# A selective scan in which TensorE forms nine of the 32 products u times B

## The chip, the cores and the metric

The kernel runs on the eight NeuronCores of one Trainium2 chip. Each core computes 256 of the 2048 tokens; no data pass between cores. The time is the device time of the slowest core in microseconds. Each core has five engines that run their own queues in order and meet only at semaphores: TensorE (PE), VectorE (DVE), ScalarE (ACT), GpSimd (POOL) and SyncE (SP), which here issues the DMAs.

## The reference

Four sublayers follow each other on x of shape (4, 512, 256): a Mamba-like layer, a mixture of eight experts, a chunked state-space layer, and the experts again. The change touches the first. Cut to what matters:

```python
h = rmsnorm(x);  xc, z = split(h @ in_proj_w.T)
xc = silu(causal_conv(xc))                       # 4 taps, 256 x 256 each
delta, Bm, Cm = split(xc @ x_proj_w.T)           # 64 | 16 | 16
delta = softplus(delta @ dt_proj_w.T + dt_proj_b)
deltaA = exp(delta[..., None] * A)               # 16 states n
BX = (delta * xc)[..., None] * Bm[:, :, None, :] # u times B, u = delta * xc
hs[t] = deltaA[t] * hs[t-1] + BX[t]              # over 512 tokens
y = einsum('blhn,bln->blh', hs, Cm) + D * xc
out = (y * silu(z)) @ out_proj_w.T
```

## The kernel before

A core holds 512 tokens, as two halves h of 256 (the first is the prefix of the second, and set to zero by `keep` where there is none). Channels lie on the 128 partitions in two groups k, so a tile of one half is 128x512. There are 16 states n and two halves: 32 steps, step = 16 h + n. For each step:

- PE broadcasts row n of B to all partitions, a bf16 matmul with a selector (`broadcast_B`, L1046), into one of three PSUM banks (`bx`: two of m_Bps and m_mix_bank).
- ACT forms exp(delta A), two activations of 128x256 (`decays`, L1227), six tiles deep.
- DVE multiplies the bank by u in place (`inject`, L1367), and scans each channel group over time (`scan`, L1378, two instructions), from the bank and the decays into `hs`.
- POOL multiplies hs by the broadcast C (`read_out`, L931), in the first half after a copy of the last column (L927). Both of its inputs lie in SBUF.
- PE adds the result into m_yps with an identity matmul in f32 (`accumulate`, L1056).

All lie in queues written out by hand: tables such as `front_pieces`, `ffn_pieces`, `pieces`, `between` and `after_scan` name what an engine does after step n of a half, or between the two scans of a step. PE's broadcast for step s + 2 comes before its accumulation of s - 2. The work put between belongs to the second half's front (convolutions, x_proj, dt_proj, softplus, step size), to the split of the expert weights into a high part on ACT (L272) and a low part on DVE (`split.low`, L278), and to the gate (`gate(0)`, L1388), out_proj(0) (L1080) and the first expert layer. DVE's `split.scales` (L262 to L268) prepares the factors of that split on tiny tiles; `split_bc` (L1332 to L1335) splits B and C in three bf16 parts; `softplus_in` (L1343, L1346) and `step_size` (L1351) surround ACT's softplus.

Of the kernel before, what the change touches and what calls it, by code (L numbers as in the profile page):

```python
# [698 lines left out]
def phase_mamba_ffn(nc, sems, x_res, ident, keep, keep_dram, s_keep, w, x_dram, load_later, bias, split, ssd, region, const,  # L699
# [10 lines left out]
    HT, XC, CV, Z, DBC, DT = range(6)  # L710
    WARM_UP = 10
    with ExitStack() as ctx:
# [6 lines left out]
        def sem(name):  # L719
# [42 lines left out]
        g = sb("g", [P, KD, TH])  # L762

# [16 lines left out]
        s_id = sem("ident_ready")  # L780
        s_pad = sem("conv_pad_ready")
# [26 lines left out]
        s_bx = sem("bx_ready")  # L808
        s_dA = sem("dA_ready")
# [23 lines left out]

        front_banks = ({HT: front[0][:], XC: front[1][:], CV: front[0][:], Z: yps[:].rearrange("p k t -> p (k t)"),
                        DBC: front[0][:], DT: front[1][:]},
                       {HT: Bps[:, 1].rearrange("p i t -> p (i t)"), XC: mix_bank[:],
                        CV: turn_bank[:], Z: front[1][:], DBC: front[0][:], DT: front[1][:]})
        order = [(0, HT), (0, XC), (1, HT), (0, CV), (0, DBC), (0, Z), (0, DT), (1, XC), (1, CV), (1, Z), (1, DBC), (1, DT)]

        def bank_of(h, use):  # L840
            return front_banks[h][use]
# [55 lines left out]
        def _(pool):  # L897
# [5 lines left out]
            nc.gpsimd.memset(xc[:, :, 0:CT - 1], 0.0).then_inc(s_pad, 1)  # L903
# [70 lines left out]
        def _(pe):  # L974
# [23 lines left out]
            def conv(h, m, j):  # L998
# [3 lines left out]
                if h == 0 and m == 0 and j == 0:  # L1002
                    pe.wait_ge(s_pad, 1)
                    pe.wait_ge(s_wc, 32)
# [43 lines left out]

            def accumulate(step):
# [48 lines left out]
            def add_up():  # L1098
# [15 lines left out]
            dt_proj(0)  # L1114
            in_proj(1, XC, 0, 0)
# [35 lines left out]
            ffn_pieces = {3: lambda: out_proj(0), 5: lambda: accumulate_skip(1), 6: lambda: (pe.wait_ge(split.s_step, 4), turn_pair(0)),  # L1151
# [31 lines left out]
        def _(act):  # L1183
# [36 lines left out]
            def decays(h, n):  # L1220
# [5 lines left out]
                for m in range(KD):  # L1226
# [3 lines left out]

            act.wait_ge(s_sel1, 1)
# [15 lines left out]
            pieces = {0: lambda: split.square(act, 0), 1: lambda: split.square(act, 1), 2: lambda: split.square(act, 2),  # L1247
                      3: lambda: split.square(act, 3), 4: lambda: (take_conv(1), take_z(1)), 7: lambda: take_dlow(1),
                      9: lambda: split.high(act, 0), 10: lambda: split.high(act, 1), 11: lambda: softplus(1)}
            for n in range(LEAD):  # L1250
                decays(0, n)
# [1385 lines left out]
```

## Time and profile before

| | |
|---|---|
| median of 3 runs | 240.09 us (239.27 to 241.12) |
| profiled execution | 238.19 us |
| its span on the slowest core (core 2) | 236.1 us; the others 232.8 to 235.8 |
| busy of the span | PE 83%, DVE 76%, ACT 49%, POOL 38% |

The span runs from the first to the last instruction of a core; the execution's own time also has what lies around it. Starts of instructions are in us from the start of the span. Two instructions of one engine overlap a little in the trace, so what one costs is read from its start to the next one's start.

### The profile page before, as it was taken

To read this page: it belongs to the slowest core of one execution; us is meant where nothing else is said; L and a number is where in the kernel's file an instruction comes from. 1 tells how busy PE (TensorE), PEld (TensorE's weight loads), DVE (VectorE), ACT (ScalarE), POOL (GpSimd) and SP (SyncE) were. 2 spreads that over 40 slices of the span, in tenths; PEclk is the share of its full clock that TensorE was granted. 3 is DMA by queue.
4 is the path that set the end of the run, shared out by engine and by line. 5 is a ranking of instruction groups with operands and counts; after the bars stand their busy time and mean duration, and the time that the engine had idled before them with its cause. 6 is when DMAs were issued, how large, how long until landed. Compare 5 with 4: busy or idle time off the path is not lost. (4 is left out here: it accounts for less than half of the span.)

```text
span 236.1 us, 3614 instructions; the slowest of 8 cores (232.8 to 236.1 us)
## 1 busy us (share of the span) xinstructions
PE 195.4 (83%) x1222; PEld 128.0 (54%) x1222; DVE 178.8 (76%) x413; ACT 115.8 (49%) x217; POOL 90.3 (38%) x134
## 2 busy tenths in 40 slices
PE   7489999875558397799898997879888999998981
PEld 6368776432213153434257654754777998964640
DVE  1249489999999989999889874847999756476442
ACT  8113599996359740762123453439852224424240
POOL 6234007754635443646529451302069400102111
PEclk9759999999965769999999999999999999999998
DMA  4849647302200120200000000000012121000000
GB/s 112 248 123 294 200 188 203 104 10 83 64 25 25 64 92 1 71 17 0 0 3 0 0 1 0 4 0 0 3 14 27 15 23 21 3 0 0 3 22 22
DMA packets 18588, 12.31 MB, mean 52 GB/s; under 512 B 11910, under 2 KB 17034, under 8 KB 18570
## 3 DMA queue, kind: packets, MB, share of 16 engines
q1 hardware_dynamic: 18570, 12.08, 18.2%
q8 instruction: 10, 0.16, 0.3%
q14 instruction: 8, 0.07, 0.1%
HBM read 11.25 MB, written 0.29 MB: 49 GB/s over the span
## 5 line engine op out<-in xcount | busy, mean ns | idle before, releaser
L931 POOL TENSOR_TENSOR shared_region<-shared_region,m_c_sb 128x512 f32<-128x512 f32 x31 | 39.3, 1267 | 17.4 <-DVE shared_region L1378 17.4
L1056 PE MATMUL m_yps<-shared_region,ident 128*128 128x512 f32 x64 | 37.6, 674 | 3.9 <-DVE m_g L1388 3.5
L1227 ACT ACTIVATE shared_region<-m_delta,m_a_neg 128x256 f32<-128x256 f32 x64 | 27.5, 496 | 9.4 <-DVE shared_region L1378 6.9
L1056 PEld LDWEIGHTS m_yps<-shared_region,ident 128*128 128x128 f32 x64 | 13.7, 218 | 8.4 <-issue 5.0
L1046 PE MATMUL m_Bps<-m_bc,m_sel 96*128 96x512 bf16 x22 | 9.3, 428 | 9.5 <-DVE shared_region L1378 9.5
L674 DVE SCALAR_TENSOR_TENSOR f_acc<-f_s,f_gate,f_acc 128x256 f32<-128x256 f32 x30 | 15.0, 500 | 2.5 <-ACT f_s L543 1.5
L543 ACT ACTIVATE f_s<-m_front,scale_back 128x512 f32<-128x512 f32 x12 | 8.2, 687 | 17.0 <-PE m_front L494 17.0
L1378 DVE TENSOR_TENSOR_SCAN shared_region<-shared_region,m_carry,m_Bps 128x256 f32<-128x256 f32 x22 | 15.8, 740 | 0.9
L1367 DVE TENSOR_TENSOR m_Bps<-m_u,m_Bps 128x512 f32<-128x512 f32 x22 | 14.9, 676 | 0.0
L1378 DVE TENSOR_TENSOR_SCAN shared_region<-shared_region,m_Bps 128x256 f32<-128x256 f32 x22 | 14.1, 673 | 0.8
L927 POOL COPY m_carry<-shared_region 128x2 f32<-128x2 f32 x16 | 3.0, 185 | 30.2 <-DVE shared_region L1378 30.2
L491 PE MATMUL m_front<-f_parts,f_zh 128*128 128x512 f16 x48 | 14.3, 379 | 0.0
L1046 PEld LDWEIGHTS m_Bps<-m_bc,m_sel 96*128 96x128 bf16 x22 | 2.3, 104 | 19.6 <-DVE shared_region L1378 18.7
L1818 POOL TENSOR_TENSOR s_rr<-s_ms,shared_region 128x1 f32<-128x1 f32 x2 | 1.1, 546 | 24.5 <-DVE s_ms L2503 24.5
L1006 PE MATMUL m_front<-m_xc,m_w_conv 128*128 128x256 f32 x32 | 9.6, 466 | 0.8 <-ACT m_xc L1194 0.8
L2484 DVE SCALAR_TENSOR_TENSOR s_st<-s_st,s_ecs,s_sps 128x64 f32<-128x64 f32 x32 | 6.5, 273 | 4.1 <-PE s_sps L2035 4.0
L2243 ACT ACTIVATE s_e<-s_dps 128x512 f32<-128x512 f32 x8 | 4.7, 593 | 9.0 <-PE s_dps L1996 9.0
L1996 PE MATMUL s_dps<-shared_region,s_mst 128*128 128x128 f32 x64 | 9.0, 283 | 0.2 <-DVE s_mst L2418 0.2
L491 PE MATMUL m_front<-f_parts,f_zl 128*128 128x512 f16 x24 | 9.1, 379 | 0.0
L1298 DVE BATCH_NORM_STATS2 m_stats<-x_res 128x6 f32<-128x256 f32 x4 | 1.5, 419 | 10.0 <-DMA x_res<-in_L_attn_a_x 10.0
L1006 PEld LDWEIGHTS m_front<-m_xc,m_w_conv 128*128 128x128 f32 x32 | 7.5, 242 | 2.8 <-ACT m_xc L1194 1.5
L83 ACT ACT_TABLE_LOAD x7 | 9.0, 1283 | 0.1
(405 smaller groups left out, 506.3 us busy)
## 6 DMA issues: line engine op xcount, KB each, us to landing
m_c_sb<-m_c_rows SPq DMA_DIRECT2D x8, 512.0 KB, 3.8
split_whole<-in_L_ffn_expert_w SPq DMA_DIRECT2D x8, 256.0 KB, 8.0
s_w_in<-in_L_attn_b_W_in SPq DMA_DIRECT2D x2, 656.0 KB, 7.6
m_w_conv<-in_L_attn_a_conv_w SPq DMA_DIRECT2D x1, 1024.0 KB, 9.2
x_res<-in_L_attn_a_x SPq DMA_DIRECT2D x2, 256.0 KB, 7.5
m_w_in<-in_L_attn_a_in_proj_w SPq DMA_DIRECT2D x1, 512.0 KB, 6.6
s_w_out<-in_L_attn_b_W_out SPq DMA_DIRECT2D x1, 512.0 KB, 7.2
shared_region<-s_y SPq DMA_DIRECT2D x32, 16.0 KB, 1.9
```

The lines of the kernel that those rows point to most:

```text
L83: self.nc.scalar.activation(self.out[:, self.n:self.n + 1], self.one[:], func)
L491: nc.tensor.matmul(hps, z_part[:, q, k, :], self.weights.parts[:, j, w_part, k, :], start=(k == 0 and z_part is self.zh and w_part == 0), ...
L543: nc.scalar.activation(self.s[:, q, EB * j:EB * (j + 1), :].rearrange("p e n -> p (e n)"), self.h_bank(unit), ACT.Silu, scale=self.scale.b ...
L674: ins = nc.vector.scalar_tensor_tensor(acc, self.s[:, q, e, :], gate, acc, ALU.mult, ALU.add)
L931: nc.gpsimd.tensor_tensor(hc[:, step % NHC], hs[:, step % NHS], bc_mid(c_sb[:, quad % 2, n % NCQ, :], KD), ALU.mult).then_inc(s_hc, 1)
L1006: mm = nc.tensor.matmul(bank_of(h, CV)[:, m * TH:(m + 1) * TH], w_conv[:, j, k, m * P:(m + 1) * P], xc[:, k, h * TH + j:h * TH + j + TH], ...
L1046: nc.tensor.matmul(bx[step % len(bx)], sel[:, n, :], bc_mid(bc3[:, h, :], KD), start=True, stop=True).then_inc(s_B, 1)
L1056: nc.tensor.matmul(yps[:].rearrange("p k t -> p (k t)"), ident[:], hc[:, step % NHC].rearrange("p k t -> p (k t)"), start=(n == 0), stop=( ...
L1227: ins = nc.scalar.activation(dA[:, step % NDA, m, :], delta[:, h, m, :], ACT.Exp, scale=a_neg[:, m, n:n + 1])
L1367: nc.vector.tensor_tensor(bank, u[:, h], bank, ALU.mult).then_inc(s_bx, 1)
L1378: ins = nc.vector.tensor_tensor_scan(hs[:, step % NHS, m, :], dA[:, step % NDA, m, :], bx[step % len(bx)][:, m, :], carry[:, n, m:m + 1] i ...
L1996: mm = nc.tensor.matmul(dps[:, j % 2, i, :], mst[:, m, hg * NQ:(hg + 1) * NQ, :].rearrange("p h s -> p (h s)"), tri_c[:].rearrange("p c t ...
```

## The change

For steps 8, 10, 12, 13, 14, 15, 19, 21 and 23 (`BY_PE`) PE forms the product and DVE's `inject` returns at once. Four f32 matmuls per step (two token tiles by two channel groups) multiply u, turned so that tokens lie on the partitions, by a 128x128 diagonal of B's 128 values. For this:

- PE turns B of a half (`turn_b`) and u of a half (`turn_u`) into the bank `spare`; ACT takes both to SBUF (`take_b`, `take_u`), u into g and y2.
- ACT forms the two diagonals of a step, identity times a column of turned B (`diagonal`), two slots deep, in hT. From the third on it waits for PE's product of two before.
- `split.high(act, 2)` moves from the second half's table to the first's, ahead of softplus(1).
- gate(0) moves from after step 18 to between its scans; split.low 2 from step 18 to 19, split.low 3 from 20 to 21; out_proj(0) on PE from after step 19 to after step 18.
- Two semaphores, of the identity and the convolution's pad, become one.

```diff
+    BY_PE = (8, 10, 12, 13, 14, 15, NS + 3, NS + 5, NS + 7)
...
+        u_turned = (g[:].rearrange("p k t -> p (k t)"), y2[:].rearrange("p k t -> p (k t)"))
+        b_diag = hT[:].rearrange("p i (k t) -> p i k t", k=TB)
...
+            def turn_b(h):
+
+                pe.wait_ge(s_dlow, h + 1)
+                if h == 1:
+                    pe.wait_ge(s_inj, operand(U_TURNED, 0))
+                for t in range(TB):
+                    mm = nc.tensor.matmul(bank_of(h, BT)[:, 2 * NS * t:2 * NS * (t + 1)], dlow[R:R + 2 * NS, t * P:(t + 1) * P],
+                                          ident[R:R + 2 * NS, R:R + 2 * NS], start=(t == 0), stop=(t == TB - 1),
+                                          skip_group_check=True)
+                mm.then_inc(s_full, 1)
+
+            def turn_u(h):
+
+                pe.wait_ge(s_u, h + 1)
+                pe.wait_ge(s_inj, operand(B_TURNED, h))
+                for t in range(TB):
+                    for k in range(KD):
+                        mm = nc.tensor.transpose(bank_of(h, UT)[:, t * D + k * P:t * D + (k + 1) * P],
+                                                 u[:, h, k, t * P:(t + 1) * P], ident[:])
+                mm.then_inc(s_full, 1)
+
+            def inject(step):
+
+                h, n = divmod(step, NS)
+                wait_if(pe, s_scan, step - len(bx) + 1)
+                pe.wait_ge(s_inj, operand(DIAGONAL, step))
+                bank = bx[step % len(bx)]
+                for t in range(TB):
+                    for k in range(KD):
+                        mm = nc.tensor.matmul(bank[:, k, t * P:(t + 1) * P], u_turned[h][:, t * D + k * P:t * D + (k + 1) * P],
+                                              b_diag[:, BY_PE.index(step) % 2, t, :], start=(t == 0 and k == 0),
+                                              stop=(t == TB - 1 and k == KD - 1), skip_group_check=True)
+                mm.then_inc(s_B, 1)
...
                 if step > 0 and step + 2 < 2 * NS:
-                    broadcast_B(step + 2)
+                    if step + 2 in BY_PE:
+                        inject(step + 2)
+                    else:
+                        broadcast_B(step + 2)
...
             dt_proj(0)
+            turn_b(0)
             in_proj(1, XC, 0, 0)
...
-            front_pieces = {0: lambda: convs(1, 3, 5), 1: lambda: convs(1, 5, 7), 2: lambda: convs(1, 7, 8),
+            front_pieces = {0: lambda: convs(1, 3, 5), 1: lambda: convs(1, 5, 7), 2: lambda: (convs(1, 7, 8), turn_u(0)),
                             3: lambda: (in_proj(1, Z, KD, 0), in_proj(1, Z, KD, 1)), 4: lambda: add_up(),
-                            6: lambda: x_proj(1), 8: lambda: dt_proj(1), 10: lambda: accumulate_skip(0)}
+                            6: lambda: x_proj(1), 8: lambda: (turn_b(1), dt_proj(1)), 10: lambda: accumulate_skip(0),
+                            15: lambda: turn_u(1)}
...
+            def diagonal(step):
+
+                h, n = divmod(step, NS)
+                at = BY_PE.index(step)
+                act.wait_ge(s_inj, operand(B_TURNED, h))
+                if at >= 2:
+                    act.wait_ge(s_B, BY_PE[at - 2] + 1)
+                for t in range(TB):
+                    ins = nc.scalar.activation(b_diag[:, at % 2, t, :], ident[:], ACT.Copy, scale=b_turned[:, h, t, n:n + 1])
+                ins.then_inc(s_inj, 1)
...
+                      2: lambda: split.square(act, 2), 3: lambda: (split.square(act, 3), take_u(0), diagonal(8)),
+                      4: lambda: (take_conv(1), take_z(1)), 6: lambda: diagonal(10), 7: lambda: take_dlow(1),
+                      8: lambda: diagonal(12), 9: lambda: (diagonal(13), take_b(1), split.high(act, 0)),
+                      10: lambda: (diagonal(14), split.high(act, 1)),
+                      11: lambda: (diagonal(15), split.high(act, 2), softplus(1))}
...
             def inject(step):
 
+                if step in BY_PE:
+                    return
...
-                dve.wait_ge(s_bx, step + 1)
+                dve.wait_ge(*(s_B, step + 1) if step in BY_PE else (s_bx, dve_injects(step)))
```

Three places in the queues. First DVE around steps 13 to 15. L1351 and L1358 are the step size of the second half and u; L278 is a low part of an expert weight. Before:

```order
L278 SCALAR_TENSOR_TENSOR f_parts<-split_whole,split_up,f_parts 128x1024
L1378 SCALAR_TENSOR_TENSOR shared_region<-shared_region,m_Bps 128x256
L1367 TENSOR_TENSOR m_mix_bank<-m_u,m_mix_bank 128x512
L1378 SCALAR_TENSOR_TENSOR shared_region<-shared_region,m_mix_bank 128x256
L1351 TENSOR_TENSOR m_delta<-m_delta,m_sp_in 128x512
L1358 TENSOR_TENSOR m_u<-m_delta,m_xs 128x512
L1378 SCALAR_TENSOR_TENSOR shared_region<-shared_region,m_mix_bank 128x256
L1367 TENSOR_TENSOR m_Bps<-m_u,m_Bps 128x512
L1378 SCALAR_TENSOR_TENSOR shared_region<-shared_region,m_Bps 128x256
```

With the change, from the same low part on (here L1463 is the scan, L1441 and the line ahead of it u and the step size):

```order
L278 SCALAR_TENSOR_TENSOR f_parts<-split_whole,split_up,f_parts 128x1024
L1463 SCALAR_TENSOR_TENSOR shared_region<-shared_region,m_Bps 128x256
L1463 SCALAR_TENSOR_TENSOR shared_region<-shared_region,m_mix_bank 128x256
L1434 TENSOR_TENSOR m_delta<-m_delta,m_sp_in 128x512
L1441 TENSOR_TENSOR m_u<-m_delta,m_xs 128x512
L1463 SCALAR_TENSOR_TENSOR shared_region<-shared_region,m_mix_bank 128x256
L1463 SCALAR_TENSOR_TENSOR shared_region<-shared_region,m_Bps 128x256
L278 SCALAR_TENSOR_TENSOR f_parts<-split_whole,split_up,f_parts 128x1024
L1463 SCALAR_TENSOR_TENSOR shared_region<-shared_region,m_Bps 128x256
```

The products (L1367) between scans are gone, so a scan follows the scan before it at once, and L1351 or L278 comes one product sooner after it.

Second, DVE around steps 18 and 19, before: the low part stands between the scans of 18, the gate (L1388) after them, and a product ahead of step 19.

```order
L1367 TENSOR_TENSOR m_Bps<-m_u,m_Bps 128x512
L1378 SCALAR_TENSOR_TENSOR shared_region<-shared_region,m_carry,m_Bps 128x256
L278 SCALAR_TENSOR_TENSOR f_parts<-split_whole,split_up,f_parts 128x1024
L1378 SCALAR_TENSOR_TENSOR shared_region<-shared_region,m_carry,m_Bps 128x256
L1388 TENSOR_TENSOR m_g<-m_yps,m_sz 128x512
L1367 TENSOR_TENSOR m_Bps<-m_u,m_Bps 128x512
L1378 SCALAR_TENSOR_TENSOR shared_region<-shared_region,m_carry,m_Bps 128x256 x2
```

With the change, the gate is L1473 and the scan L1463:

```order
L1452 TENSOR_TENSOR m_Bps<-m_u,m_Bps 128x512
L1463 SCALAR_TENSOR_TENSOR shared_region<-shared_region,m_carry,m_Bps 128x256
L1473 TENSOR_TENSOR m_g<-m_yps,m_sz 128x512
L1463 SCALAR_TENSOR_TENSOR shared_region<-shared_region,m_carry,m_Bps 128x256 x2
L278 SCALAR_TENSOR_TENSOR f_parts<-split_whole,split_up,f_parts 128x1024
L1463 SCALAR_TENSOR_TENSOR shared_region<-shared_region,m_carry,m_Bps 128x256
L1452 TENSOR_TENSOR m_mix_bank<-m_u,m_mix_bank 128x512
```

The gate now stands between the scans of step 18, the low part between those of step 19, and the product of step 19 is gone.

Third, PE around the same steps. Before, L1046 is the broadcast, L1056 the accumulation, L1080 out_proj(0):

```order
L1046 MATMUL m_Bps<-m_bc,m_sel 128x512
L1056 MATMUL m_yps<-shared_region,ident 128x512
L1046 MATMUL m_mix_bank<-m_bc,m_sel 128x512
L1056 MATMUL m_yps<-shared_region,ident 128x512
L1046 MATMUL m_Bps<-m_bc,m_sel 128x512
L1056 MATMUL m_yps<-shared_region,ident 128x512
L1080 MATMUL m_front<-m_w_out,m_g 128x256 x4
```

With the change, L1097 is the new product, L1109 the accumulation, L1065 the broadcast, L1133 out_proj(0):

```order
L1065 MATMUL m_Bps<-m_bc,m_sel 128x512
L1109 MATMUL m_yps<-shared_region,ident 128x512
L1097 MATMUL m_Bps<-m_hT,m_y 128x128 x4
L1109 MATMUL m_yps<-shared_region,ident 128x512
L1065 MATMUL m_mix_bank<-m_bc,m_sel 128x512
L1109 MATMUL m_yps<-shared_region,ident 128x512
L1133 MATMUL m_front<-m_w_out,m_g 128x256 x4
L1097 MATMUL m_Bps<-m_hT,m_y 128x128 x4
L1109 MATMUL m_yps<-shared_region,ident 128x512
```

The product of step 19 stands ahead of the accumulation of step 15, and out_proj(0) ahead of the product of step 21.

## Rows read from the trace of the kernel before

**Rows 1.** Windows of ten us: length, busy time by engine, PEclk, DMA share, GB/s.

```profile
60.00:70.00 10.00, 5.25 (x11) 1.45 (x9) 9.75 (x17) 4.57 (x6) 4.80 (x7) 0.83 0.17 52
```

**Rows 2.** Timeline of DVE, steps 5, 7 and 8: start, length, instruction.

```profile
43.67 0.67 DVE L1367 TENSOR_TENSOR m_mix_bank<-m_u,m_mix_bank 128x512 f32<-128x512 f32 x1
44.43 1.26 DVE L1378 TENSOR_TENSOR_SCAN shared_region<-shared_region,m_mix_bank 128x256 f32<-128x256 f32 x2
...
50.21 0.67 DVE L1367 TENSOR_TENSOR m_mix_bank<-m_u,m_mix_bank 128x512 f32<-128x512 f32 x1
50.80 1.00 DVE L262 TENSOR_SCALAR split_up_short<-split_root 128x2 bf16<-128x2 f32 x1
...
52.37 1.25 DVE L1378 TENSOR_TENSOR_SCAN shared_region<-shared_region,m_mix_bank 128x256 f32<-128x256 f32 x2
```

**Rows 3.** Timeline of POOL, the copy and read-out of step 7.

```profile
50.36 0.18 POOL L927 COPY m_carry<-shared_region 128x2 f32<-128x2 f32 x1 [0.54 <-DVE shared_region L1378]
50.50 1.27 POOL L931 TENSOR_TENSOR shared_region<-shared_region,m_c_sb 128x512 f32<-128x512 f32 x1
```

**Rows 4.** Timeline of DVE in the state-space layer.

```profile
178.16 1.29 DVE L2407 TENSOR_TENSOR s_y<-s_xg,s_gw 128x256 f32<-128x256 f32 x1
...
180.26 1.62 DVE L2484 SCALAR_TENSOR_TENSOR s_st<-s_st,s_ecs,s_sps 128x64 f32<-128x64 f32 x8
...
186.01 0.41 DVE L2407 TENSOR_TENSOR s_y<-s_xg,s_gw 128x256 f32<-128x256 f32 x1
```

**Rows 5.** Timeline of POOL in the same stretch.

```profile
177.18 1.99 POOL L1827 TENSOR_TENSOR s_xdl<-s_xg,s_dl 128x512 f32<-128x512 f32 x1 [0.23 <-DVE s_dl L2439]
179.13 3.89 POOL L1813 TENSOR_TENSOR s_mst<-s_dA,shared_region 128x2048 f32<-128x2048 f32 x1
```

**Rows 6.** Timeline of DVE, steps 10 to 14.

```profile
55.48 0.68 DVE L1367 TENSOR_TENSOR m_Bps<-m_u,m_Bps 128x512 f32<-128x512 f32 x1
...
57.10 0.28 DVE L1334 CAST m_bc<-m_rest 32x256 bf16<-32x256 f32 x1
...
60.99 0.67 DVE L1367 TENSOR_TENSOR m_Bps<-m_u,m_Bps 128x512 f32<-128x512 f32 x1
...
62.47 0.43 DVE L1346 TENSOR_SCALAR m_sp_in<-m_delta 128x512 f32<-128x512 f32 x1
...
63.99 0.67 DVE L1367 TENSOR_TENSOR m_Bps<-m_u,m_Bps 128x512 f32<-128x512 f32 x1
...
65.35 1.27 DVE L278 SCALAR_TENSOR_TENSOR f_parts<-split_whole,split_up,f_parts 128x1024 f16<-128x1024 f32 x1
...
68.50 0.73 DVE L1351 TENSOR_TENSOR m_delta<-m_delta,m_sp_in 128x512 f32<-128x512 f32 x1
```

**Rows 7.** Timeline of DVE, step 21 and the residual sum after it.

```profile
86.93 0.67 DVE L1367 TENSOR_TENSOR m_Bps<-m_u,m_Bps 128x512 f32<-128x512 f32 x1
88.45 0.69 DVE L1406 TENSOR_TENSOR x_res<-x_res,m_front 128x512 f32<-128x512 f32 x1 [0.84 <-PE m_front L1080]
```

**Rows 8.** Timeline of PE: a broadcast, two accumulations, four f32 products.

```profile
42.72 0.38 PE L1046 MATMUL m_Bps<-m_bc,m_sel 96*128 96x512 bf16 x1
42.94 1.02 PE L1056 MATMUL m_yps<-shared_region,ident 128*128 128x512 f32 x2
...
71.01 1.91 PE L1056 MATMUL m_yps<-shared_region,ident 128*128 128x512 f32 x2
...
125.31 1.06 PE L508 MATMUL m_mix_bank<-f_diag,f_s 128*128 128x128 f32 x8
```

**Rows 9.** Timeline of ACT: a high part, decays, the softplus.

```profile
53.40 1.14 ACT L272 ACTIVATE f_parts<-split_whole,split_up 128x1024 f16<-128x1024 f32 x1
54.44 0.89 ACT L1227 ACTIVATE shared_region<-m_delta,m_a_neg 128x256 f32<-128x256 f32 x2
...
62.93 0.63 ACT L1216 ACTIVATE m_sp_in<-m_sp_in 128x512 f32<-128x512 f32 x1 [5.76 <-DVE m_sp_in L1346]
```

**Rows 10.** Timeline of DVE, the copy that waits for in_proj(1).

```profile
30.07 0.69 DVE L1323 COPY m_xc<-m_mix_bank 128x512 f32<-128x512 f32 x1 [0.35 <-PE m_mix_bank L992]
```

More of the change, by code:

```diff
@@ L708, in phase_mamba_ffn @@
     NCQ = 4
-    HT, XC, CV, Z, DBC, DT = range(6)
+    HT, XC, CV, Z, DBC, DT, BT, UT = range(8)
     WARM_UP = 10
+    BY_PE = (8, 10, 12, 13, 14, 15, NS + 3, NS + 5, NS + 7)
     with ExitStack() as ctx:
@@ L831, in phase_mamba_ffn, with dve_injects, operand @@
         bias.whole = g[0:bias.E + 2]
+        u_turned = (g[:].rearrange("p k t -> p (k t)"), y2[:].rearrange("p k t -> p (k t)"))
+        b_diag = hT[:].rearrange("p i (k t) -> p i k t", k=TB)
+        def dve_injects(step):
+            return sum(s not in BY_PE for s in range(step + 1))
+        B_TURNED, U_TURNED, DIAGONAL = range(3)
+        operands = [(B_TURNED, 0), (U_TURNED, 0), (DIAGONAL, 8), (DIAGONAL, 10), (DIAGONAL, 12), (DIAGONAL, 13), (B_TURNED, 1),
+                    (DIAGONAL, 14), (DIAGONAL, 15), (U_TURNED, 1)] + [(DIAGONAL, step) for step in BY_PE if step >= NS]
+        def operand(kind, of):
+            return operands.index((kind, of)) + 1
         front_banks = ({HT: front[0][:], XC: front[1][:], CV: front[0][:], Z: yps[:].rearrange("p k t -> p (k t)"),
-                        DBC: front[0][:], DT: front[1][:]},
+                        DBC: front[0][:], DT: front[1][:],
+                        BT: spare[:], UT: spare[:]},
                        {HT: Bps[:, 1].rearrange("p i t -> p (i t)"), XC: mix_bank[:],
-                        CV: turn_bank[:], Z: front[1][:], DBC: front[0][:], DT: front[1][:]})
-        order = [(0, HT), (0, XC), (1, HT), (0, CV), (0, DBC), (0, Z), (0, DT), (1, XC), (1, CV), (1, Z), (1, DBC), (1, DT)]
+                        CV: turn_bank[:], Z: front[1][:], DBC: front[0][:], DT: front[1][:],
+                        BT: spare[:], UT: spare[:]})
+        order = [(0, HT), (0, XC), (1, HT), (0, CV), (0, DBC), (0, Z), (0, DT), (0, BT), (1, XC), (1, CV), (0, UT), (1, Z),
+                 (1, DBC), (1, BT), (1, DT), (1, UT)]
         def bank_of(h, use):
@@ L1149, in experts @@
                 ffn.experts(pe, i, j)
[L1151 removed]
+            ffn_pieces = {2: lambda: out_proj(0), 5: lambda: accumulate_skip(1), 6: lambda: (pe.wait_ge(split.s_step, 4), turn_pair(0)),
                           8: lambda: (pe.wait_ge(bias.placed, 96), ffn.router(pe, 0, 2)),
@@ L1229, in decays, with take_b, take_u @@
                 ins.then_inc(s_dA, 1)
+            def take_b(h):
+                act.wait_ge(s_full, full(h, BT))
+                nc.scalar.activation(b_turned[:, h], bank_of(h, BT)[:, 0:TB * 2 * NS].rearrange("p (t n) -> p t n", t=TB),
+                                     ACT.Copy).then_inc(s_inj, 1)
+            def take_u(h):
+                act.wait_ge(s_full, full(h, UT))
+                nc.scalar.activation(u_turned[h], bank_of(h, UT), ACT.Copy).then_inc(s_inj, 1)
+            def diagonal(step):
[7 more added lines that the diff above has]
+                ins.then_inc(s_inj, 1)
             act.wait_ge(s_sel1, 1)
@@ L1433, in _ @@
                     pieces[n]()
-            after_scan = {2: lambda: gate(0), 9: lambda: ffn.take_logits(dve, 0, 2), 10: lambda: ffn.find_ties(dve, 0, 2),
+            after_scan = {9: lambda: ffn.take_logits(dve, 0, 2), 10: lambda: ffn.find_ties(dve, 0, 2),
                           11: lambda: ffn.rank_logits(dve, 0, 2), 13: lambda: ffn.softmax(dve, 0, 2)}
-            between = {2: lambda: split.low(dve, 2), 4: lambda: split.low(dve, 3),
+            between = {2: lambda: gate(0), 3: lambda: split.low(dve, 2), 5: lambda: split.low(dve, 3),
                        6: lambda: (ffn.normalise(dve, 0), ffn.normalise(dve, 1)),
```

19 lines of the change are left out of this document (10 added, 9 removed).

## The prediction

> **What bounds the kernel now.** I read the windows first, then the timelines of VectorE (DVE) and GpSimd (POOL), then TensorE (PE) and ScalarE (ACT). In the scan, 34 to 116 us, DVE has no idle time worth a name: in ten microseconds of it DVE is busy 9.75, PE 5.25, ACT 4.57, POOL 4.80 [rows 1]. A step is one product u times B in PSUM (L1367) and two scans (L1378); the others follow. So what comes off DVE's queue comes off the time, unless the instruction that moves up then waits. Nine products are removed.
>
> **Price of a product on DVE.** Ahead of its own scan it costs 0.76 us from start to start (43.67 to 44.43). Ahead of an instruction that doesn't read it, it costs 0.59 (50.21 to 50.80) [rows 2]: 0.17 is the wait for the result. Nine of them are 6 to 7 us, the figure one would write down from the busy times alone.
>
> **What the freed time runs into.** In [rows 2] a TENSOR_SCALAR on two elements takes 1.00 us. It ends at 51.80, and POOL's read-out of the state before, which started at 50.50, ends at 51.77 [rows 3]. Later a product of two SBUF tensors takes 1.29 us at 178.16 where the same product at 186.01 takes 0.41, and POOL's operation ends at 179.17; the eight small ones at 180.26, which read PSUM and one SBUF tensor, take 1.62 together, 0.20 each, though POOL is busy the whole time [rows 4, 5]. So a DVE instruction on SBUF alone, with one source copied or scaled, or with two tensor sources, stands still until POOL is done. Its delay is POOL's end minus its own start, minus 0.14: 0.97 - 0.14 + 0.17 = 1.00, and 1.01 - 0.14 + 0.41 = 1.28. The scans, products and gates read PSUM and are exempt.
> The Trainium skill has this as a lock (SBUF — State Buffer, Who interferes with whom): DVE and GpSimd share a port pair, also used by a DVE instruction with two SBUF inputs, and the loser blocks fully. By that rule, the trace agrees; without it the sum would be 6.8 instead of 2.6.
>
> Let D be the start of whatever DVE does right after a scan. POOL's read-out ends at D + 1.56 (51.77 against 50.21) [rows 2, 3], in the second half of the scan, states 16 to 31, 0.14 earlier, as the copy ahead of it falls away (50.36 to 50.50) [rows 3]. Up to now a product filled the first 0.6 to 0.76 us after D, and what needs the port came when POOL was nearly done. The change takes that cover away.
>
> **The nine places, by D.**
> - State 8: the small scaling chain starts at D instead of D + 0.59. Its first instruction passes ahead of POOL; the next ones either stand until D + 1.42 or slip in, and L268, an SBUF one, stands in any case. From the chain's 0.57 between 51.80 and 52.37 [rows 2] I get 0.2 or 0.6 saved; I take 0.3.
> - State 10: L1334 comes at D + 1.62 now (55.48, 57.10) [rows 6]. It would come at 0.91 and stands until 1.42: saved 0.20.
> - State 12: L1346 comes at D + 1.48 (60.99, 62.47) [rows 6]; it would come at 0.90 and stands until 1.42: 0.06.
> - States 13 to 15: the low part of an expert weight (L278) or the step size (L1351) stands between the two scans. It comes at D + 1.36 (63.99, 65.35) [rows 6], would come at 0.60 and stands until 1.42: three times -0.05, nothing gained by three of the nine.
> - State 19: low part 2 is moved here from state 18, where it met no read-out. A product of 0.76 goes, a stand of 0.62 (from D + 0.66 to D + 1.28) comes: 0.14.
> - State 21: the product goes, and with it a wait of 0.84 for out_proj(0) [rows 7]: from 86.93 to 88.45, 1.52, if out_proj(0) is in time. It is called one step earlier and its gate half a step earlier. The residual sum that now follows the scan reads PSUM and is exempt.
> - State 23: nothing that needs the port follows: 0.76.
> Sum 0.3 + 0.20 + 0.06 - 0.15 + 0.14 + 1.52 + 0.76 = 2.83.
>
> In a sentence apart, a rule of the Trainium skill (VectorE: DVE Perf Modes, The DRAIN you can't avoid) says that a semaphore between chained DVE operations costs nothing extra. Here it costs 0.17 [rows 2]; by the rule states 19 and 23 would give 0.34 less and the sum below would be 2.3. The row decides.
>
> **What is added, and its cover.**
> PE: a broadcast of 0.22 from start to start becomes four f32 matmuls of 128 columns, eight records, 1.06 busy as at 125.31, some 0.87 from start to start: 0.65 more each, 1.3 at the lower of the two clocks [rows 8]. PE idles 4.75 of the ten microseconds from 60 [rows 1] and may run two states ahead. With the accumulation (1.02, [rows 8]) the work is 1.9 of a step of 3.15 for states 13 to 15 (63.99 to 68.50 - 1.36). Cover is there at the full clock; at the lower one, to which the granted clock had fallen here (0.83 over 60 to 70; the accumulation at 71.01 takes 1.91), work is 3.4 and the cover just gone, for 0.3 each. Turning u costs two times four transposes, at steps 2 and 15.
> turn_b(0) stands ahead of in_proj(1), for which DVE waits 0.35 at 30.07 [rows 10]. Four small records of at most 0.11 are up to 0.4, of which a little is lost in DVE's next wait: I take 0.25, ends 0 and 0.4.
> ACT: a diagonal is two activations of 128 columns. 256 columns take 0.40 from start to start (0.89 for two), 1024 columns 1.04 (53.40 to 54.44) [rows 9]; on that line 128 columns are 0.29, a diagonal 0.59. Ahead of softplus(1) come six of them, two turned B's at 0.2, a turned u at 0.5 and one high part moved there at 1.04: 5.5 us, against 5.76 idle [rows 9]. It still ends about where it did, 65.5 (62.93 plus 0.63, 1.28 and 0.63); its reader is L1351 at 68.50 [rows 6], 3 us later, so its cover holds. That idle time shows how far the decays, which come before it in the queue, are ahead of their scans, so a later one costs nothing.
> After state 24 the order is as before and everything moves as one; nothing there hangs on a transfer.
>
> **Sum.** 2.83 - 0.25 = 2.6. The profiled execution took 238.19 (span 236.1), so 235.6 on its scale; the median of the runs shown is 240.09, 0.8% above it, and the forecast on that scale is **237.5**, with 236.7 to 238.3 as its own range. One percent, 2.4 us, is about what a measurement can tell from no change; the forecast lies just beyond.
>
> **Rivals.**
> 1. Nothing stands for POOL. Then it is 3 x 0.59 + 3 x 0.76 (13 to 15) + 0.76 + 1.52 + 0.76 = 7.1, less 0.25: 233.3. For it: L278 and L1351 overlap POOL by 0.19 already and hardly suffer (1.27, 0.73). Against: 0.19 is just the 0.14 that costs nothing, and the three long stands. 12%.
> 2. Half of it: on some states DVE takes the port first and POOL, which has slack, stands; 235.3. For it: POOL starts only 0.15 to 0.3 after D. Against: except in state 8, DVE's instruction comes at 0.6 or later. 8%.
> 3. out_proj(0) is late again. The accumulation of state 15, for which the gate waits, is now queued behind the product of 19 on PE, which waits for scan 16; the gate is wanted sooner, and the clock had fallen by then (0.83 over 60 to 70, and 1.91 for an accumulation at 71.01) [rows 1, 8]. Up to the 0.84 comes back and 0.3 for states 13 to 15: 1.5 gained, 238.6. 20%.
> 4. Slower: ACT becomes the bound ahead of state 14. Its diagonals 14 and 15 wait for PE's products 12 and 13 and softplus(1) stands behind them in the same queue. It decides from 3.3 us late (5.76 - 5.5 + 3.0), and the kernel is slower than before from 5.9. If an activation with a scale column took 1.04 whatever its width, 12 of them would be 9.0 late, 5.7 of it would reach DVE, and the time would be 243.2. Against: 256 columns take 0.40 [rows 9]. 5%.
>
> **Numbers.** Forecast 55%, of which 33 lie beyond 1% and 22 within. Faster: 33 + 12 + 8 = 53%. Within 1%: 22 + 20 = 42%. Slower 5%. The range leaves out rival 4 and most of rival 1: 234.6 to 239.3.
>
> **What the profile after would show.** Right: L278 at 2.0 to 2.1 us in states 13, 15 and 19 (1.27 now), L1351 at about 1.5 there, L1346 near 0.9, and state 8's chain with a long instruction, each ending with POOL's read-out; the step from 12 to 16 as long as before; add_output(0) without a wait; state 23 0.76 shorter. Wrong: those at their old lengths and the scan 7 us shorter; a wait of DVE for PE or ACT in the nine states; the gate waiting for the accumulation.

## The result, and the profile after

The changed kernel takes 238.77 us (median of 20 runs, 236.57 to 250.81), the kernel before 239.81 in the same session (20 runs, 238.63 to 253.35). Ratios here and below leave out executions in which one die of the chip ran longer than the other at a lower granted clock, a state that comes with any kernel. This one is 0.9941, 95% interval 0.9918 to 0.9964: 1.4 us faster, between 0.9 and 2.0. The profiled execution took 237.56 us, its slowest core (6) spans 235.5; before, 238.19 and 236.1 (core 2). So the forecast's direction holds, and its gain of 2.6 was nearly twice what came.

The scan gave more than forecast. From the first scan to the first logits (about 63 us, state 0 to behind state 31) a core takes 63.2 us on all eight cores, 66.1 to 66.7 before. Timeline of DVE on core 6, states 8 and 10, 12 to 15, 19 and 21; it answers to [rows 2], [rows 6] and [rows 7]:

```profile
50.26 0.15 DVE L262 TENSOR_SCALAR split_up_short<-split_root 128x2 bf16<-128x2 f32 x1
...
50.80 1.09 DVE L268 TENSOR_SCALAR scale_bias_up<-split_ones,split_up_all 96x128 bf16<-96x128 f32 x1
51.82 1.25 DVE L1463 TENSOR_TENSOR_SCAN shared_region<-shared_region,m_mix_bank 128x256 f32<-128x256 f32 x2
...
55.95 0.68 DVE L1417 CAST m_bc<-m_rest 32x256 bf16<-32x256 f32 x1
...
61.12 0.95 DVE L1429 TENSOR_SCALAR m_sp_in<-m_delta 128x512 f32<-128x512 f32 x1
...
63.75 2.06 DVE L278 SCALAR_TENSOR_TENSOR f_parts<-split_whole,split_up,f_parts 128x1024 f16<-128x1024 f32 x1
...
66.90 1.51 DVE L1434 TENSOR_TENSOR m_delta<-m_delta,m_sp_in 128x512 f32<-128x512 f32 x1
...
80.24 1.87 DVE L278 SCALAR_TENSOR_TENSOR f_parts<-split_whole,split_up,f_parts 128x1024 f16<-128x1024 f32 x1
...
84.75 0.66 DVE L1491 TENSOR_TENSOR x_res<-x_res,m_front 128x512 f32<-128x512 f32 x1
```

Timeline of POOL, the read-outs under three of them (as [rows 3]):

```profile
50.55 1.27 POOL L950 TENSOR_TENSOR shared_region<-shared_region,m_c_sb 128x512 f32<-128x512 f32 x1
...
63.45 1.27 POOL L950 TENSOR_TENSOR shared_region<-shared_region,m_c_sb 128x512 f32<-128x512 f32 x1
...
66.60 1.26 POOL L950 TENSOR_TENSOR shared_region<-shared_region,m_c_sb 128x512 f32<-128x512 f32 x1
```

The low part L278 took 1.27 and takes 2.06, the step size L1434 took 0.73 and takes 1.51, L1429 took 0.43 and takes 0.95, L268 takes 1.09, L1417 0.68 (0.28 before). Those whose old length is known end within 0.05 us of POOL's end, less 0.14, plus that length: for the low part 64.72 - 0.14 + 1.27 is 65.85, and it ends at 65.81. No instruction that reads PSUM grew. The residual sum at 84.75 has no wait (0.84 before).

The front (the work ahead of the first scan) paid what was forecast: turn_b(0) starts at 27.76, in_proj(1) 0.55 later, and the copy that waits for it waits 0.91 where it waited 0.35 [rows 10].

```profile
30.34 0.69 DVE L1406 COPY m_xc<-m_mix_bank 128x512 f32<-128x512 f32 x1 [0.91 <-PE m_mix_bank L1011]
```

The loss lies 180 us in, where the state-space layer ends. ACT forms a square (L2343) over a tile that SP's transfers (32 of 16 KB, in two batches) must have read first; PE needs the square. ACT and PE before, core 4:

```profile
197.49 0.63 ACT L2258 ACTIVATE s_y<-s_y 128x512 f32<-128x512 f32 x1 [3.46 <-DMA shared_region<-s_y]
```

```profile
198.18 1.05 PE L2080 MATMUL s_mps<-shared_region,s_y 128*128 128x1 f32 x8 [0.86 <-ACT s_y L2258]
...
200.16 1.55 PE L2019 MATMUL s_yps<-s_e,shared_region 128*32 128x32 f32 x64
```

The same with the change, core 4, and windows of two us (columns as in [rows 1]):

```profile
196.30 0.63 ACT L2343 ACTIVATE s_y<-s_y 128x512 f32<-128x512 f32 x1 [4.69 <-DMA shared_region<-s_y]
```

```profile
196.99 1.05 PE L2165 MATMUL s_mps<-shared_region,s_y 128*128 128x1 f32 x8 [2.08 <-ACT s_y L2343]
...
199.40 2.32 PE L2104 MATMUL s_yps<-s_e,shared_region 128*32 128x32 f32 x64
```

```profile
196.00:198.00 2.00, 1.01 (x9) 1.02 (x10) 0.06 (x1) 1.68 (x4) 0.00 (x0) 1.00 0.00 0
198.00:200.00 2.00, 2.00 (x26) 1.77 (x27) 1.31 (x4) 1.41 (x2) 0.55 (x1) 0.61 0.00 0
200.00:202.00 2.00, 2.00 (x58) 1.94 (x54) 1.05 (x5) 0.00 (x0) 0.55 (x1) 0.54 0.03 8
```

The square comes later, PE idles 2.08 us in place of 0.86, and behind that its granted clock falls from 1.00 to about half (2.4 to 1.2 GHz) for some 3 to 4 us, in which the 64 small matmuls take 2.32 where they took 1.55. I measured both over all cores, from the first state update of that layer: the square starts 18.9 to 20.45 us after it (mean 19.7; before 18.45 to 19.3, mean 18.8), and where the clock falls the last stretch, from the second expert layer's statistics to the end, takes 32.95 to 33.0 in place of 31.67. That was so on one of eight cores before and on five with the change; the clock of two others was down from 7 to 4 us ahead of that state update, which cost them 0.9 us.

### The profile page after: what moved, and what is told of

Read it like the earlier page. It is cut to its first block and busy times, and to the rows that moved or that the text cites. A ratio compares the mean times of both kernels' runs of the same rounds, so it can differ in the third digit from the quotient of the medians.

```text
span 235.5 us, 3804 instructions; the slowest of 8 cores (230.9 to 235.5 us)
## 1 busy us (share of the span) xinstructions
PE 201.1 (85%) x1301; PEld 137.7 (58%) x1301; DVE 176.6 (75%) x404; ACT 122.1 (52%) x239; POOL 90.3 (38%) x134
## 5 line engine op out<-in xcount | busy, mean ns | idle before, releaser
L1109 PE MATMUL m_yps<-shared_region,ident 128*128 128x512 f32 x64 | 34.2, 620 | 2.0 <-DVE m_g L1473 1.7
L1463 DVE TENSOR_TENSOR_SCAN shared_region<-shared_region,m_carry,m_Bps 128x256 f32<-128x256 f32 x22 | 15.9, 740 | 0.8
L1109 PEld LDWEIGHTS m_yps<-shared_region,ident 128*128 128x128 f32 x64 | 11.6, 196 | 5.3 <-POOL shared_region L950 2.3
L1463 DVE TENSOR_TENSOR_SCAN shared_region<-shared_region,m_Bps 128x256 f32<-128x256 f32 x22 | 13.9, 671 | 0.6
L1452 DVE TENSOR_TENSOR m_Bps<-m_u,m_Bps 128x512 f32<-128x512 f32 x16 | 10.8, 677 | 0.0
L2550 DVE TENSOR_TENSOR s_e<-s_e,s_cbm 128x512 f32<-128x512 f32 x8 | 6.8, 867 | 3.0 <-ACT s_e L2328 3.0
L491 PEld LDWEIGHTS m_front<-f_parts,f_zh 128*128 128x128 f16 x48 | 4.7, 97 | 6.8 <-issue 2.9
L2081 PEld LDWEIGHTS s_dps<-shared_region,s_mst 128*128 128x128 f32 x64 | 8.0, 191 | 0.9 <-DVE s_mst L2503 0.6
```

The source lines that it names most:

```text
L491: nc.tensor.matmul(hps, z_part[:, q, k, :], self.weights.parts[:, j, w_part, k, :], start=(k == 0 and z_part is self.zh and w_part == 0), ...
L1109: nc.tensor.matmul(yps[:].rearrange("p k t -> p (k t)"), ident[:], hc[:, step % NHC].rearrange("p k t -> p (k t)"), start=(n == 0), stop=( ...
L1452: nc.vector.tensor_tensor(bank, u[:, h], bank, ALU.mult).then_inc(s_bx, 1)
L1463: ins = nc.vector.tensor_tensor_scan(hs[:, step % NHS, m, :], dA[:, step % NDA, m, :], bx[step % len(bx)][:, m, :], carry[:, n, m:m + 1] i ...
L2081: mm = nc.tensor.matmul(dps[:, j % 2, i, :], mst[:, m, hg * NQ:(hg + 1) * NQ, :].rearrange("p h s -> p (h s)"), tri_c[:].rearrange("p c t ...
L2550: nc.vector.tensor_tensor(e[:, j], e[:, j], bc_mid(cbm[:, m * P:(m + 1) * P], NG), ALU.mult).then_inc(s_em, 1)
```

## The experiments

Each ratio is to the kernel before in the same session.

**The changed kernel again.** No edit.

> The changed kernel once more. The first scan to first logits is 63.2. Of interest is the end: from the state-space layer's first state update to the end the eight cores took 53.7 to 55.8 us before (seven of eight 53.7 to 54.4) and 54.2 to 56.6 with the change. If that is the change's own, this run shows the same 54.2 to 56.6; if it is chance of the moment at which the end is reached, the cores scatter between the two groups otherwise than in the first profile. In either case a core whose spread transfers are waited for until more than 19.2 us behind the first update shows the lower clock right behind and 1.3 us more to its end.

238.03 us, ratio 0.998 (0.995 to 1.0009). Scan 63.2 on seven cores, 63.6 on one; square at 18.7 to 20.3; clock fallen at the end on four cores, in the middle on one. So the change was 0.6% faster in one session and 0.2% in the other, there within the noise of no change. The gain of the scan is steady, the loss behind it too.

**Three of the nine back on VectorE.**

```diff
-    BY_PE = (8, 10, 12, 13, 14, 15, NS + 3, NS + 5, NS + 7)
+    BY_PE = (8, 10, 12, NS + 3, NS + 5, NS + 7)
```

> The change with states 13, 14 and 15 given back to VectorE (broadcast, product, three diagonals fewer); states 8, 10, 12, 19, 21, 23 stay on TensorE. Theory of the cover (a product in front of an instruction that needs GpSimd's port only fills time in which that instruction would stand): these three gave -0.05 each, so the stretch from the first scan to the first logits stays at 63.2 to 63.4 us (66.5 before, 63.2 with the change), the low parts take 1.27 again and the time is that of the change. Rival (every product removed is worth 0.59 to 0.76): 2.3 us longer, 65.5.

237.92 us, ratio 0.9993 (0.9966 to 1.002). The scan stretch is 63.6 us on seven cores, 0.4 longer than with all nine (65.4 on the eighth, whose granted clock had fallen at state 10, on which below). But none of that is the three products: the scan of state 16 starts 38.85 us after that of state 0 in both kernels, on those seven. The 0.4 comes at state 24, where a scan waits 0.46 for ACT's decays, which I did not expect. Timeline of DVE, core 0, states 13 to 15 and 19:

```profile
64.02 1.27 DVE L278 SCALAR_TENSOR_TENSOR f_parts<-split_whole,split_up,f_parts 128x1024 f16<-128x1024 f32 x1
...
67.17 0.73 DVE L1434 TENSOR_TENSOR m_delta<-m_delta,m_sp_in 128x512 f32<-128x512 f32 x1
...
79.72 1.87 DVE L278 SCALAR_TENSOR_TENSOR f_parts<-split_whole,split_up,f_parts 128x1024 f16<-128x1024 f32 x1
```

With the product back in front of them L278 and L1434 have their old lengths, and 19, left on PE, still stands. Three products off DVE gave nothing at all.

**Without POOL's read-out.** The read-outs of steps 12 to 14 are left out, so the outputs lack those states' share.

```diff
+                if step in (12, 13, 14):
+                    nc.gpsimd.memset(hc[:, step % NHC, 0, 0:1], 0.0).then_inc(s_hc, 1)
+                    return
```

> The change, but GpSimd leaves out the products with C of states 12, 13 and 14 of the first half and clears one column in their place; what these states add to y is left out of the result. Theory of the cover: with nothing reading on GpSimd, the low parts in states 13 and 15 fall from 2.06 to 1.26 us and the step size in 14 from 1.51 to 0.73, and the stretch from first scan to first logits from 63.2 to 60.8. Rival (they are long because TensorE writes PSUM or ScalarE is busy at the time): they stay at 2.06 and 1.51, and the stretch at 63.2.

236.23 us, ratio 0.9891 (0.9844 to 0.9939). Scan 60.8 to 61.4 on six cores (64.7 on two, on which below). Timeline of DVE, core 1:

```profile
60.49 1.25 DVE L278 SCALAR_TENSOR_TENSOR f_parts<-split_whole,split_up,f_parts 128x1024 f16<-128x1024 f32 x1
62.84 0.66 DVE L1437 TENSOR_TENSOR m_delta<-m_delta,m_sp_in 128x512 f32<-128x512 f32 x1
65.32 1.26 DVE L278 SCALAR_TENSOR_TENSOR f_parts<-split_whole,split_up,f_parts 128x1024 f16<-128x1024 f32 x1
74.53 1.88 DVE L278 SCALAR_TENSOR_TENSOR f_parts<-split_whole,split_up,f_parts 128x1024 f16<-128x1024 f32 x1
```

Only POOL's work was taken away, and exactly the instructions over it are short again; the one in state 19, where POOL still works, is not. That DVE stood for POOL is shown. By the Trainium skill (SBUF — State Buffer, Who interferes with whom) whichever of DVE and GpSimd issues first holds the shared port pair for its whole instruction, and the other blocks fully; the 0.8 us that vanish here agree.

**Products where nothing needs the port.** Seven states behind whose scans no port-needing instruction comes early.

```diff
-    BY_PE = (8, 10, 12, 13, 14, 15, NS + 3, NS + 5, NS + 7)
+    BY_PE = (8, 9, 11, NS + 2, NS + 4, NS + 5, NS + 7)
```

> Seven states on TensorE, chosen where nothing behind the scan needs the port: 8, 9, 11, 18, 20, 21, 23 (10, 12 to 15 and 19 go back to VectorE, so that the products cover the scaling, the low parts and the step size). Theory of the cover: against the change plus 0.76 for each of 9, 11, 18 and 20, less 0.3 for read-outs that now come late, less 0.2 and 0.1 for 10 and 12, 0.14 for 19, plus 0.15 for 13 to 15: 2.4 us shorter, 60.8 (60.2 to 61.5) from first scan to first logits, and 1.5% below the kernel before. Rival (the number of products counts): two fewer are 1.4 longer than the change.

235.74 us, ratio 0.9895 (0.9857 to 0.9932): two products fewer on PE, and 2.5 us faster than before. Scan 60.6 on two cores; on the other six 61.9 to 62.6, by a wait that I had not priced. DVE, then PE, core 0:

```profile
77.45 0.69 DVE L1473 TENSOR_TENSOR m_g<-m_yps,m_sz 128x512 f32<-128x512 f32 x1 [1.16 <-PE m_yps L1109]
```

```profile
72.38 2.04 PE L1097 MATMUL m_Bps<-m_hT,m_y 128*128 128x128 f32 x8 [1.91 <-ACT m_hT L1306]
74.22 1.92 PE L1109 MATMUL m_yps<-shared_region,ident 128*128 128x512 f32 x2
```

The gate waits for an accumulation behind a product that takes 2.04 at the lower clock (1.13 on the two cores at the full one).

**The gate half a step later.** The kernel above, with gate(0) after both scans of state 18.

```diff
-            between = {2: lambda: gate(0), 3: lambda: split.low(dve, 2), 5: ...
+            between = {3: lambda: split.low(dve, 2), 5: ...
-            after_scan = {9: ...
+            after_scan = {2: lambda: gate(0), 9: ...
```

> The kernel with states 8, 9, 11, 18, 20, 21 and 23 on TensorE, with the gate of the first half after both scans of state 18 in place of between them. In that kernel the gate waited 1.16 us for the accumulation of state 15 where TensorE ran at half clock (six of eight cores, stretch from first scan to first logits 61.9 to 62.6), and not at all at the full clock (two cores, 60.6). One scan later, 0.65 of the wait is covered. Expected: 61.1 to 61.9 on those six, 60.6 on the others, ratio to the kernel before 0.985 to 0.990. Rival: the wait moves to the residual sum after state 20, which needs out_proj(0), or to the product of state 21; then 61.9 or more stays.

235.29 us, ratio 0.9875 (0.9849 to 0.99). Scan 60.6 to 61.7, as expected. On all eight cores the clock had fallen in the middle of the state-space layer, 79.7 to 79.8 us from logits to state update in place of 79.0.

**The kernel before, again, and its tail with PE kept busy.** The first has no edit:

> The kernel before, unchanged, for a second profile of it. Theory: the late part of the changed kernel loses time because its scan is shorter. Then the stretch from the first state update of the state-space layer to the end is 53.7 to 54.4 us here again on at least six of the eight cores (54.2 to 56.6 with the change), with TensorE's granted clock at 0.5 to 0.7 behind the wait for ACT's square on at most two of them. Rival: that stretch scatters from execution to execution whatever the kernel; then three or more cores are above 55 us here.

238.29 us, a single execution. Square at 17.9 to 19.0, no core's clock fallen at the end, one in the middle. With the first profile: one of 16 cores at the end, against nine of 16 for the change. The late loss belongs to the change. The other is the control for the fillings that follow:

```diff
+                keep_busy(nc, decay_banks[1][:, 0:P], ident, 2)   # ahead of turn_bc's wait
+                if m == 0:
+                    keep_busy(nc, mps[:, T - P:T], ident, 4)      # ahead of the wait for the square
```

> The kernel before with the two late fillings (two matmuls ahead of the turned B and C, four ahead of the wait for ACT's square). Control for the kernels with fillings: in the two profiles of the kernel before the clock fell late on one of eight cores each. If the late falls belong mostly to the shortened scan, filling is worth little here: ratio 0.995 to 1.000. Rival: the fillings are worth as much here as with the change (0.990 to 0.994), and are then no account of what the change lost.

240.66 us, ratio 1.0099 (1.0067 to 1.013), slower by 2.3 us, which neither expectation had. The filling delays nobody: PE ends it and still waits 0.7 to 1.7 us for the square. But the square itself is late on every core, 19.65 to 20.6, and the clock falls on seven of eight. The reason stands in the DMA view, 40 slices of 68 ns, of the last two transfers, core 5 each (q8 and q14 are queues that bring instructions). Before:

```profile
GB/s 1 0 0 0 10 60 88 51 27 8 0 0 0 3 31 83 73 35 18 0 0 0 0 0 0 0 0 0 0 0 0 0 0 0 0 0 0 0 0 0
DMA packets 546, 0.03 MB, mean 12 GB/s; under 512 B 546, under 2 KB 546, under 8 KB 546
...
shared_region<-s_y SPq DMA_DIRECT2D x1, 16.0 KB, 1.9
```

With six more matmuls in PE's queue, at the same place of the layer:

```profile
GB/s 7 0 0 0 2 276 82 71 28 13 0 0 0 0 14 62 85 44 18 11 9 4 5 8 0 0 0 0 0 0 0 0 0 0 0 0 0 0 0 0
DMA packets 555, 0.05 MB, mean 18 GB/s; under 512 B 554, under 2 KB 554, under 8 KB 554
...
q8 instruction: 1, 0.02, 2.2%
...
shared_region<-s_y SPq DMA_DIRECT2D x1, 16.0 KB, 2.8
```

One packet of the instruction queue q8 (the 276 GB/s) lands among the transfers. What it held back trails out five slices longer, and the last transfer lands after 2.8 us in place of 1.9. The last transfer took 2.8 to 3.3 us on seven cores; on the eighth it was issued 1.2 us or more later than on the others. In the 16 core profiles of the kernel before, q8's packets come 7 to 8.5 us after the first state update, among the first transfers of the second batch, and 20 or 21 after it, past the square; here the second comes at 17 or 18 on all eight. With the change they come at 4.6 to 5.6 and at 9.4 to 10.8, inside the second batch, on all 16 cores of its two profiles; the batches, from the first issue to the end of the last, then take 25.3 to 27.9 us (24.9 to 25.8 before). The edit added work to PE's queue alone, and q14's packets kept their places, so q8 carries PE's instructions. By the Trainium skill (Runtime: NRT & Kernel Launch, Instruction fetch mechanics) each engine's instructions come in 16 KiB blocks over a DMA queue of its own, and the cost of a block is mostly hidden. The 0.02 MB packets agree; the cost does not where transfers on the path share the engines: here 0.9 us.

With the change the last transfer lands 1.9 us after its issue, as before, on all 16 cores. There the issues themselves are late. Timeline of SP, core 4 with the change, the issue right behind q8's packet, and one of the same batch on core 4 before:

```profile
186.71 1.26 SPq L1942 DMA_DIRECT2D shared_region<-s_y  x1
```

```profile
190.30 0.61 SPq L1857 DMA_DIRECT2D shared_region<-s_y  x1
```

In the profiles of all kernels here, 112 cores, the second batch's 16 issues take 10.66 us plus whatever single ones take beyond 0.6, to within 0.02 us. That excess is 0.5 us on average before and 1.5 with the change, and the square comes 0.9 later. On all 16 cores of the change an issue under way or begun within half a microsecond of q8's packet takes 0.95 to 1.93 us. The long issue goes where the packet goes: with six states the packet comes at 12.1 to 12.5 and the issue at 12.4 to 12.8, on all eight cores. So the packet delays the batch in both forms, by a longer issue or, at the batch's end, by a later landing.

**The changed kernel with PE kept busy.** Four matmuls ahead of the wait for the square:

> The changed kernel with four f32 matmuls of 128 columns more (0.87 us) on TensorE, into columns of the bank that nobody reads, ahead of the first tile's wait for ACT's square in the state-space layer. Theory: where that wait leaves TensorE idle for over about 1.3 us the granted clock falls to half and costs 1.3 us by the end; TensorE is there 0.9 to 2.1 us ahead of the square, so the filling delays nobody. Expected: the stretch from the second expert layer's first statistics to the end 31.7 us on all cores but those with the longest waits (32.95 on five of eight before the filling), span of the slowest core shorter by 0.5 to 1.3, ratio to the kernel before 0.987 to 0.992. Rival: the clock falls for another reason (or later); then the 32.95 stays on about as many cores and the ratio is 0.994 to 0.998, that of the change.

236.41 us, ratio 0.9931 (0.9904 to 0.9958). The last stretch is 31.7 to 32.0 on all eight cores, with squares at 18.0 to 19.5, and six cores span 230.7 to 232.5. The other two span 236.4 and 236.9, by the scan: 65.7 us. (The profiled execution, 238.91 us, was the longest of the twelve; the same long scan, 64.7 and 65.4 us, stands in the profiles of two kernels above.) There PE's clock was 0.50 from 54 us on. Windows, DVE and ACT of core 1:

```profile
54.00:58.00 4.00, 4.00 (x12) 2.34 (x12) 3.75 (x8) 3.58 (x11) 2.76 (x4) 0.50 0.39 127
58.00:62.00 4.00, 4.00 (x10) 2.14 (x9) 3.18 (x6) 1.44 (x3) 1.40 (x2) 0.50 0.00 0
```

```profile
59.93 0.69 DVE L1452 TENSOR_TENSOR m_mix_bank<-m_u,m_mix_bank 128x512 f32<-128x512 f32 x1 [0.73 <-PE m_mix_bank L1065]
...
66.56 0.69 DVE L1463 TENSOR_TENSOR_SCAN shared_region<-shared_region,m_Bps 128x256 f32<-128x256 f32 x1 [1.65 <-ACT shared_region L1285]
...
70.79 0.69 DVE L1434 TENSOR_TENSOR m_delta<-m_delta,m_sp_in 128x512 f32<-128x512 f32 x1 [1.20 <-ACT m_sp_in L1276]
```

```profile
63.41 0.69 ACT L1306 ACTIVATE m_hT<-ident,m_b_turned 128x128 f32<-128x128 f32 x2 [3.96 <-PE m_Bps L1097]
```

PE at half clock is busy throughout; ACT waits 3.96 us with a diagonal for the product two before, and softplus and decays behind it are late. It is the lower clock of rival 3 with the ACT queue of rival 4, seen on 5 of 40 cores in the profiles of the kernels that have the product of state 10 on PE and no filling ahead of it. Ahead of the fall PE had idled 2.00 us, waiting for the diagonal of state 10. Eight matmuls there:

```diff
+                if step == 10:
+                    keep_busy(nc, bank[:, 0, 0:P], ident, 8)
                 pe.wait_ge(s_inj, operand(DIAGONAL, step))
```

> The changed kernel with eight f32 matmuls of 128 columns (1.74 us at full clock) on TensorE ahead of the product of state 10, into the bank that this product overwrites; TensorE idles 2.00 us there, waiting for ACT's diagonal. In some cores of some executions the granted clock is 0.5 for 8 to 10 us behind that idle stretch, VectorE then waits 0.5 to 1.2 us two or three times for TensorE or ACT, and the scan takes 64.6 to 65.7 us in place of 63.2. Theory: the idle stretch sets this off. Expected: all eight cores at 63.2 us, no fall of the clock between states 10 and 13, the tail unchanged (still 32.95 on several cores), ratio to the kernel before 0.991 to 0.995. Rival: the fall comes without it, or the filling delays the product at the lower clock; then 64 or more on one or more cores, and 0.995 to 1.0.

236.89 us, ratio 0.9947 (0.992 to 0.9974). Scan 63.2 to 63.4 on all cores; the clock fell at the end on five. Then all three fillings:

> The changed kernel with all three fillings of TensorE: eight matmuls ahead of the product of state 10, two ahead of the turned B and C, four ahead of the wait for ACT's square. If the clock took what is missing between the 3.2 us won in the scan and the measured 1.4, all cores show 63.2, 79.0 and 31.7 us in the scan, the middle and the end, and the ratio to the kernel before is 0.984 to 0.988 (3.2 of 238 is 0.987; less the rest of the late transfers). Rival: other losses, above all the later transfers, hold it; 0.990 or more.

236.08 us, ratio 0.9905 (0.9869 to 0.9941), on the rival's side of the two expectations, and the interval reaches both. Scan 63.2, middle 79.0 on all cores; at the end two of eight still fall, those with the latest squares (20.45 and 19.9). Against the change's own ratios, 0.994 and 0.998 in other sessions, the fillings bring back about 1 us; the late squares keep the rest. None of 16 cores with the filling at state 10 had the 65 us scan; at 5 in 40 without, that alone does not settle that the idle stretch sets it off.

**The best version.** The seven states, the later gate and two fillings, in the middle and at the end:

> The kernel above with both fillings: four f32 matmuls ahead of the wait for the square, and two ahead of the turned B and C in the middle of the state-space layer's front (TensorE idles 0.76 us there, and on six of eight cores the granted clock fell soon after, 0.6 to 0.9 us longer). Expected if the fall of the clock is set off by these idle stretches: 79.0 us from first logits to first state update on most cores (79.5 to 79.9 without filling), 31.7 at the end, and 0.6 to 0.9 us less than the kernel above: ratio 0.981 to 0.987. Rival: filling changes nothing in the middle, or delays what stands behind it; then the same as the kernel above or slower by up to 0.4.

233.40 us, ratio 0.9807 (0.9787 to 0.9827), 4.6 us faster than the kernel before. The middle is 79.0 on all eight cores (79.7 to 79.8 on all eight without), the end 31.7 on all. Two fillings more, one behind state 14 and one ahead of the product of state 18:

> The kernel with states 8, 9, 11, 18, 20, 21 and 23 on TensorE, the later gate and the two late fillings, with two fillings more: eight matmuls after state 14's work, where TensorE idles 2.1 us ahead of a broadcast, and four ahead of the product of state 18, where it idles 1.4 to 1.9. Theory: the first idle stretch sets off the half clock at states 15 to 18, for which the gate waits 1.1 us on most cores. Expected: 60.6 us from first scan to first logits on all cores (now 61.0 to 61.9, 60.6 on one), ratio 0.976 to 0.981. Rival: the clock falls anyway and the filling at the lower clock delays the product of state 18; then 61.9 or more and 0.982 to 0.986.

234.20 us, ratio 0.9819 (0.9772 to 0.9867). The scan is 60.6 on all eight cores as expected, and the gate waits no more:

```profile
76.81 0.67 DVE L1476 TENSOR_TENSOR m_g<-m_yps,m_sz 128x512 f32<-128x512 f32 x1
```

Seven cores span 228.0 to 231.4, but one had its square at 20.2, lost its clock and spans 233.2. The slowest core counts: this profiled execution took 236.33 us, and all but one of the other five between 232.92 and 234.44. The ratio is about that of the kernel above and missed the 0.976 to 0.981 expected; what held the others, which were not profiled, is not shown.

## Why the prediction was right, and where it was not

**The scan, by its terms**, as start of each state's scan against before (slowest core of each): state 8 gave 0.59 (0.3 said), 10 0.20 (0.20), 12 0.06 (0.06), 13 to 15 0.00 (-0.15), 19 0.17 (0.14), 21 1.54 (1.52), 23 0.77 (0.76). The terms make 3.33, the scan as a whole gave 3.36, and 2.83 was forecast. The mechanism, nine products gone and most of their worth taken by POOL's read-outs, is shown three ways: by the long instructions, by leaving out read-outs, and by choosing other states. State 8 was mis-sized: L262 to L267 slipped in ahead of or under the read-out at full speed (0.15 to 0.17 each, the first ahead of it) and only L268 stood, until the read-out's end; it was the other of the two ends I gave, 0.6. The three stands of states 13 to 15 cost 0.78 or 0.79 each and not 0.82, just the product's worth.

**The front**: 0.25 said, DVE's wait longer by 0.56, of which 0.24 comes back before the first scan: 0.3.

**ACT**: a diagonal 0.58 from start to start (0.59 said), the softplus on time on most cores. On some it was not: the cover that I found "just gone" at the lower clock cost 2.5 us where the clock fell at state 10, not 0.3 per state, since the price of the cover took PE's lateness alone. That ACT waits for PE with softplus behind it stood only in rival 4, at 5% and for another cause.

**The step that failed** is "after state 24 ... everything moves as one; nothing there hangs on a transfer". The square hangs on a transfer. Some 2 of the 3.2 us won were gone by the end on the slower cores: 0.9 by a later square, 1.3 by the clock that falls behind PE's longer wait. The first was set off not by time but by code: more instructions in PE's queue moved a block of them into the batch. That a block inside a batch delays it is shown by the control and by the long issues, whose excess of 1.0 us is enough for the 0.9 by which the square came later. The seven-state kernel, with its packet at 11 to 11.6 and squares from only 18.25 to 19.4, is no exception: on seven of its cores the clock had fallen in the middle, and the second batch began 5.5 us after the state update in place of 6.2. In the first profile of the change the five cores with three long issues (over 0.75 us) have the latest squares, 19.9 to 20.45, and the three with two 18.9 to 19.4. Why a packet costs one issue 0.3 us and another 1.3 stays open.

Whether the clock falls behind the square is not settled by the square's time (one core kept it with 19.31 us, another lost it with 19.16), nor by PE's wait alone. Of the 112 cores, the clock of 31 had fallen in the middle of the layer, and none of these fell at the end, though six of them waited 1.65 to 2.73 us there. Of the other 81, all 20 that waited over 1.3 us fell, none of the 44 that waited under 0.98 did, and of the 17 between 12 did. What about the earlier fall spares the later one stays open.

That the measured time lies inside the forecast range is in part luck: 0.5 us more from the scan than said, and some 2 us lost on the slower cores in a stretch priced at nothing.

The rivals: nothing standing (1) and half of it (2) are refuted by the long instructions. Rival 3's end, 1.5 gained, is close to what came, but out_proj(0) was in time.

## What to carry to other kernels

Before work is taken off an engine, look at what moves up and which port, bank or engine it then meets; the cheapest product to remove is one whose removal uncovers nothing. Price a step at both granted clocks, with everything queued behind whoever waits for it. And look past the edited stage for the next wait on a DMA: a shift of the instruction stream alone can move it, so a control with neutral instructions added is worth one run before a late loss is explained.

## What was not expected of the hardware

A packet of PE's instruction queue among small transfers held the last one back by 0.9 us, and six neutral matmuls (12 records, 1.3 us of idle time filled) made the kernel 1% slower. Behind an idle stretch of PE of 0.8 to 2.3 us the granted clock was at half for 3 to 10 us on some cores and not on others, and in the middle of the state-space layer two filled matmuls (0.4 us) went with a kept clock on all 32 cores of the four kernels that had them there, where it fell on 31 of 80 without; a core whose clock fell there never lost it again at the end. And a DVE instruction stood for POOL to within 0.1 us of the same moment each time, whatever its own length.
